# Sign-softmax attention in split float32: the odd query tile's diagonal block in one plain product

### Which function is being tuned?

```python
# layer norm, 16 heads of 128, causal, 4 sequences of 1024 rows of 256; all float32
scores = einsum('bqhd,bkhd->bhqk', rotary(q), rotary(k)) / sqrt(128)
scores = where(causal, scores, 0)
max_v  = max(abs(scores), axis=-1)
sgn    = sign(scores)
attn_w = sgn * exp(sgn * scores - max_v)          # 0 beyond the diagonal
attn   = attn_w / (sum(abs(attn_w)) + 1e-6)
z      = einsum('bkhd,bhqk->bqhd', v, attn)
x      = x + einsum('bqhd,hdm->bqm', z, W_O) + b_O
x      = x + gated_ffn(layernorm(x))              # 256 -> 704 -> 256
```

### What does the change do?

The last key block's weights, those of the odd tile alone, are copied whole in float32 to `wd` by ScalarE, with no low part by VectorE. V's odd row tiles stay whole in float32 in `v_rows`. The block is then one matmul of plain float32 operands and 128 columns, added to the right half of the bank after the other products. The zero columns and the reordering of the blocks go; row tile 7 of V, used only as such a block, is no longer split.

```diff
-        v_sb = sb("v_sb", [P, 2, 2, TILES, 2 * DH], F32R)
+        v_sb = sb("v_sb", [P, 2, 2, TILES - 1, 2 * DH], F32R)
-        wt = sb("wt", [P, 2, 2, TILES, 2 * P], F32R)
+        wt = sb("wt", [P, 2, 2, TILES - 1, 2 * P], F32R)
+        wd = sb("wd", [P, 2, P])
-        vraw = sb("vraw", [P, 2, 2 * DH])
+        v_rows = sb("v_rows", [P, 1 + 2 * (TILES // 2), 2 * DH])
...
+        def v_odd(ring, unit):
+            return 1 + (TILES // 2) * ring + unit
+
+        def v_unit(ring, unit):
+            if unit == TILES // 2 - 1:
+                return v_rows[:, 0:1, :]
+            odd = v_odd(ring, unit)
+            return v_rows[:, 0:odd + 1:odd, :]
+
+        def v_split(ring, part, unit):
+            return v_sb[:, ring, part, 2 * unit:min(2 * unit + 2, TILES - 1), :]
...
             def transposes(tile, it):
-                order = [i] + list(range(i)) if i % 2 else list(range(i + 1))
...
-                        k = order[first + j]
+                        k = first + j
...
             def weigh_values(pr, it):
-                for s in range(2 * p + 2):
-                    key = 2 * p + 1 if s == 0 else s - 1
-                    last = product(zp[:, 0:256],
-                                   [v_sb[:, head // 2 % 2, q, key, DH * (head % 2):DH * (head % 2 + 1)] for q in range(2)],
-                                   [wt[:, pr % 2, q, s, :] for q in range(2)], s == 0, s == 2 * p + 1)
+                ring, cols = head // 2 % 2, slice(DH * (head % 2), DH * (head % 2 + 1))
+                for key in range(2 * p + 1):
+                    product(zp[:, 0:256], [v_sb[:, ring, q, key, cols] for q in range(2)],
+                            [wt[:, pr % 2, q, key, :] for q in range(2)], key == 0, key == 2 * p, check=False)
+                pe.wait_ge(wd_ready, it * ITER_PAIRS + pr + 1)
+                last = nc.tensor.matmul(zp[:, P:2 * P], v_rows[:, v_odd(ring, p), cols], wd[:, pr % 2, :],
+                                        start=False, stop=True, skip_group_check=True)
                 last.then_inc(z_ready, 1)
...
             def v_high(n, ring, unit):                       # ScalarE
                 act.wait_ge(vraw_ready, n + 1)
-                copy(v_sb[:, ring, 0, 2 * unit:2 * unit + 2, :], vraw[:, :, :]).then_inc(v_hi, 1)
+                copy(v_split(ring, 0, unit), v_unit(ring, unit)).then_inc(v_hi, 1)
...
             def wt_high(tile, it):                           # ScalarE
                 for n, first, count in tile_chunks(tile):
-                    at = first + 1 - i % 2
                     act.wait_ge(tp_ready, it * ITER_CHUNKS + n + 1)
-                    copy(wt[:, tile // 2 % 2, 0, at:at + count, P * (i % 2):P * (i % 2 + 1)],
-                         tp[:, n % TP_RING, 0:P * count].rearrange("p (j n) -> p j n", n=P)).then_inc(wt_hi, 1)
+                    bank = tp[:, n % TP_RING, :]
+                    if i % 2 and first + count == i + 1:
+                        count -= 1
+                        copy(wd[:, tile // 2 % 2, :], bank[:, P * count:P * (count + 1)]).then_inc(wd_ready, 1)
+                    copy(wt[:, tile // 2 % 2, 0, first:first + count, P * (i % 2):P * (i % 2 + 1)],
+                         bank[:, 0:P * count].rearrange("p (j n) -> p j n", n=P)).then_inc(wt_hi, 1)
...
             def wt_low(tile, it):                            # VectorE
                 for n, first, count in tile_chunks(tile):
-                    at = first + 1 - i % 2
+                    if i % 2 and first + count == i + 1:
+                        count -= 1
...
-            for r in range(2):
-                for q in range(2):
-                    nc.gpsimd.memset(wt[:, r, q, 0, 0:P].bitcast(F32), 0.0).then_inc(zero_done, 1)
```

More of the change, by code:

```diff
@@ L202, in build @@
         h_hl = [x_[:, 1, 0:HT * HALF].rearrange("p (h n) -> p h n", h=HT) for x_ in (qk_flat, v_flat)]
-        dn_hl = [wt[:, 0, q, 1:1 + HT, :] for q in range(2)]
+        dn_hl = [wt[:, 0, q, 0:HT, :] for q in range(2)]
         raw_flat, swp_flat = [x_[:, :, :].rearrange("p a n -> p (a n)") for x_ in (raw, swp)]
@@ L273, in build @@
         tp_ready = sem("tp_ready")
+        wd_ready = sem("wd_ready")
         wt_hi = sem("wt_hi")
@@ L1078, in rotate_parts, with v_bias @@
                     .then_inc(raw_ready, 1)
-            def v_bias(n, ring, bank=None):
+            def v_bias(n, ring, unit, bank=None):
                 dve.wait_ge(vp_ready, n + 1)
@@ L1084, in v_bias @@
                 for j in range(2):
-                    last = nc.vector.tensor_tensor(vraw[:, j, :], bank[:, 256 * j:256 * (j + 1)],
+                    last = nc.vector.tensor_tensor(v_rows[:, v_odd(ring, unit) if j else 0, :], bank[:, 256 * j:256 * (j + 1)],
                                                    bias_sb[:, ring, 0:2 * DH], ALU.add)
@@ L1090, in v_low @@
                 dve.wait_ge(v_hi, n + 1)
-                at = slice(2 * unit, 2 * unit + 2)
-                low(v_sb[:, ring, 1, at, :], vraw[:, :, :], v_sb[:, ring, 0, at, :]).then_inc(v_lo, 1)
+                low(v_split(ring, 1, unit), v_unit(ring, unit), v_split(ring, 0, unit)).then_inc(v_lo, 1)
             def weights_low(n, pair_ring, chunk, ring):
@@ L1140, in wt_low @@
                 for n, first, count in tile_chunks(tile):
-                    at = first + 1 - i % 2
+                    if i % 2 and first + count == i + 1:
+                        count -= 1
                     dve.wait_ge(wt_hi, it * ITER_CHUNKS + n + 1)
-                    hi, lo = [wt[:, tile // 2 % 2, q, at:at + count, P * (i % 2):P * (i % 2 + 1)] for q in range(2)]
+                    hi, lo = [wt[:, tile // 2 % 2, q, first:first + count, P * (i % 2):P * (i % 2 + 1)] for q in range(2)]
                     low(lo, tp[:, n % TP_RING, 0:P * count].rearrange("p (j n) -> p j n", n=P), hi).then_inc(wt_lo, 1)
@@ L1169, in slot @@
                         dve.wait_ge(bias_in[pair % 2], it * 16 + 16 * (pair // 2 + 1))
-                    v_bias(it * ITER_VP + n, pair % 2)
+                    v_bias(it * ITER_VP + n, pair % 2, unit)
                 if not (last and s + 1 >= SLOTS):
@@ L1213, in first_v_bias @@
             def first_v_bias(unit):
-                v_bias(unit, 0, first_v_bank(unit))
+                v_bias(unit, 0, unit, first_v_bank(unit))
             def first_rotate_parts(c):
@@ L1264, in output @@
                     for k in range(2):
-                        last = nc.vector.tensor_tensor(vraw[:, k, :], tp[:, j, 256 * k:256 * (k + 1)], sdn_sb[:, :], ALU.mult)
+                        last = nc.vector.tensor_tensor(v_rows[:, k, :], tp[:, j, 256 * k:256 * (k + 1)], sdn_sb[:, :], ALU.mult)
                     last.then_inc(y_scaled, 1)
@@ L1268, in output @@
                     rows = res[h][:, 2 * j:2 * j + 2, :]
-                    nc.vector.tensor_tensor(rows, rows, vraw[:, :, :], ALU.add).then_inc(y_done, 1)
+                    nc.vector.tensor_tensor(rows, rows, v_rows[:, 0:2, :], ALU.add).then_inc(y_done, 1)
             body(0, True)
@@ L1302, in _ @@
                 pool.sem_inc(s, depth)
-            for r in range(2):
-                for q in range(2):
-                    nc.gpsimd.memset(wt[:, r, q, 0, 0:P].bitcast(F32), 0.0).then_inc(zero_done, 1)
             nc.gpsimd.memset(eps_sb[:, :], EPS_ATTN).then_inc(zero_done, 1)
-            pool.wait_ge(zero_done, 5)
+            pool.wait_ge(zero_done, 1)
             pool.wait_ge(const_in, 16 * CONSTS)
```

### Where does the old version spend its time?

The page is one execution under the profiler, slowest core; times in us unless marked ns, Lnnn a source line. Parts: engine busy times, 40 slices in busy tenths (PEclk is TensorE's granted clock), DMA queues, the critical chain, the costliest instruction groups (busy, mean ns, idle before and its releaser), DMA issues.

```text
span 2225.6 us, 42900 instructions
## 1 busy us (share of the span) xinstructions
PE 2131.2 (96%) x14336; PEld 1938.7 (87%) x14336; DVE 1883.0 (85%) x4646; ACT 1710.9 (77%) x3655; POOL 1668.8 (75%) x1849
## 2 busy tenths in 40 slices
PE   5999999999999999999999999999999999989998
PEld 4888988888998999988898999988988999978887
DVE  6998989887998989988898999989998899975643
ACT  3888888887888888887888888878888888874332
POOL 3887878887888888877887888878887888862222
PEclk8999999999999999999999999999999999989999
DMA  5332323323322222224222222224222222111000
GB/s 169 108 96 89 93 89 94 101 69 90 101 74 79 79 74 74 77 72 120 60 73 74 70 75 79 79 69 131 77 76 53 70 75 77 37 55 48 20 20 29
DMA packets 76810, 172.16 MB, mean 77 GB/s; under 512 B 11440, under 2 KB 28208, under 8 KB 72496
## 3 DMA queue, kind: packets, MB, share of 16 engines
q1 hardware_dynamic: 76592, 169.43, 26.3%
HBM read 78.16 MB, written 24.12 MB: 46 GB/s over the span
## 4 chain that ended last, share of the span: by engine, by line
PE 70%; DVE 13%; ACT 5%; issue 4%; POOL 4%; DMA 3%; SPq 0%; DVEq 0%; POOLq 0%; ACTq 0%
PE zp L536 22%; PE sc L536 20%; PE mb L536 17%; PE tp L596 7%; DVE e_sb L1106 4%; PE tp L536 3%; DVE raw L1075 3%; DMA swp<-raw 2%; DVE part L1077 2%; POOL swp L1323 1%; DVE acc L1129 1%; ACT zt L788 1%; POOL e_sb L1335 1%; DVE wt L962 1%; ACT sg L811 1%
## 5 line engine op out<-in xcount | busy, mean ns | idle before, releaser
L1335 POOL TENSOR_TENSOR e_sb<-e_sb,sg 128x128 f32<-128x128 f32 (+7 forms) x512 | 693.2, 1354 | 177.2 <-ACT e_sb L817 177.0
L536 PE MATMUL sc<-qk 128*128 128x256 f32 (+2 forms) x2304 | 543.2, 362 | 15.4 <-DVE neg_max L1112 7.3
L536 PE MATMUL zp<-wt,v_sb 128*128 128x256 f32 x3840 | 506.1, 284 | 11.1 <-DVE acc L1129 11.1
L536 PEld LDWEIGHTS zp<-wt,v_sb 128*128 128x128 f32 x3840 | 488.5, 192 | 26.3 <-issue 14.2
L536 PEld LDWEIGHTS sc<-qk 128*128 128x128 f32 x2304 | 374.3, 190 | 58.6 <-DVE neg_max L1112 11.7
L817 ACT ACTIVATE e_sb<-e_sb,neg_max 128x128 f32<-128x128 f32 (+7 forms) x512 | 397.9, 777 | 33.9 <-DVE neg_max L1112 33.7
L962 DVE TENSOR_TENSOR wt<-tp,wt 128x512 fp32r<-128x512 f32 (+3 forms) x768 | 397.7, 546 | 24.8 <-ACT wt L788 18.9
L788 ACT ACTIVATE wt<-tp 128x512 fp32r<-128x512 f32 (+3 forms) x768 | 348.1, 490 | 71.0 <-PE tp L596 67.5
L536 PE MATMUL mb<-xt,wqkv 128*128 128x512 f32 x1512 | 395.2, 397 | 3.6 <-DVE part L1077 3.6
L1106 DVE CUSTOM_DVE_ANT_0 e_sb<-sc,sg 128x128 f32<-128x128 f32 (+7 forms) x512 | 383.2, 748 | 17.8 <-POOL sg L1316 17.1
L1323 POOL TENSOR_TENSOR swp<-swp,part 128x512 f32<-128x512 f32 x256 | 355.1, 1387 | 43.8 <-DVE part L1077 25.7
(11 more groups left out here) (88 smaller groups left out, 2702.8 us busy)
## 6 DMA issues: line engine op xcount, KB each, us to landing
swp<-raw SPq DMA_DIRECT2D x512, 128.0 KB, 2.3
wqkv<-wqkv_kept SPq DMA_DIRECT2D x24, 1536.0 KB, 6.9
wqkv_kept<-wqkv SPq DMA_DIRECT2D x8, 1536.0 KB, 5.1
wo<-wo_kept SPq DMA_DIRECT2D x24, 512.0 KB, 3.3
w_stage<-w_attn SPq DMA_DIRECT2D x32, 256.0 KB, 3.1
bias_sb<-biases SPq DMA_DIRECT2D x32, 130.0 KB, 2.3
xn<-x SPq DMA_DIRECT2D x4, 1024.0 KB, 6.5
wo_kept<-wo SPq DMA_DIRECT2D x8, 512.0 KB, 6.5
```

The source lines that it names most:

```text
L536: last = nc.tensor.matmul(dst, stat[a], mov[c], start=start and n == 0, stop=stop and n == 2, skip_group_check=not check)
L1335: nc.gpsimd.tensor_tensor(e, e, sg_tile(tile), ALU.mult).then_inc(w_ready, 1)
```

### What were the times without the change?

| what | value |
|---|---|
| time, median of 3 (lowest, highest) | 2224.19 us (2223.16, 2229.44) |
| the profiled execution: time, span | 2227.45 us, 2225.6 us |
| mean granted clock of TensorE | 0.991 |
| PE busy (matmuls) | 2131.2 us, 96% |
| PEld busy (weight loads) | 1938.7 us, 87% |
| DVE (VectorE) busy | 1883.0 us, 85% |
| ACT (ScalarE) busy | 1710.9 us, 77% |
| POOL (GpSimd) busy | 1668.8 us, 75% |

### Faster or slower?

Change in run time: -1.2%.

| | before | after |
|---|---|---|
| time, median | 2225.35 us (4 runs) | 2197.45 us (4 runs, 2195.71 to 2203.28) |
| ratio, 95% interval | | 0.9877 [0.9853, 0.9901] |
| the profiled execution's span | 2225.6 us | 2194.5 us |
| PE busy | 2131.2 us | 2097.1 us |
| DVE busy | 1883.0 us | 1854.4 us |

The kernel is 1.2% faster, 27.9 us. TensorE (PE) is busy 34.1 us less, VectorE (DVE) 28.6 us less, ScalarE (ACT) 10.3 us more, and the span of the profiled execution is 31.1 us shorter.

The account below looks back on a forecast made before the run. The prediction took the kernel to be bound by TensorE nearly everywhere. From 2224 us it took 36 us for TensorE's shorter work and added 5 us for a longer wait, giving 2193 us, range 2166 to 2216 us.

Parts of the forecast that it names:

- The price of the plain matmul: Value weighting, each pair: one plain float32 matmul of 128 columns takes 0.22 us, twice a transpose; three removed matmuls took 0.36 us.
- That all of TensorE's saving is on the path: Value weighting on TensorE: each of 256 pairs gains 0.14 us, 36 us in all, since TensorE bounds nearly everywhere.
- That the copies cost nothing or a little: ScalarE and VectorE: ScalarE's 45 us more mostly hidden, VectorE relieved of one block a pair, 5 us lost to waiting.
- a longer wait at the projection bank: TensorE waits 22.5 us for VectorE there; this may grow as TensorE gets earlier, taking 5 us of the gain.
- ScalarE's additional copy: ScalarE, each pair: own copy of 283 ns, last chunk shrinks 596 to 490 ns; 45 us more in all, mostly hidden.
- TensorE's term: Value weighting on TensorE: 0.36 - 0.22 = 0.14 us gained a pair, 36 us over 256 pairs.
- the copies' term: 5 us taken off the gain for TensorE's longer wait for VectorE at the projection bank; no gain from VectorE's relief.

### Why was the prediction right in sum and wrong in two of its parts?

The time, 2197.45 us, lies in the forecast range (2166 to 2216) and 4 us from the forecast 2193. The main cause of the gain is the shorter chain of matmuls: beside 2224.58 us of the kernel before, the kernel took 2217.39 us with the changed copies of ScalarE and VectorE but TensorE's work as long as before, and 2195.94 us with the whole change. So TensorE's shorter work gives 21.5 us of 28.6, and the other 7.2 us come with the copies. The ratio of the whole change in that comparison was 0.9881 [0.9868, 0.9895], that of the copies alone 0.9970 [0.9960, 0.9980]. The two parts are taken in this order; the plain matmul with the old copies was not run.

**The price of the plain matmul: right.** The forecast put it at twice a transpose of the same size, 0.22 us, against 0.36 us for the three matmuls of 256 columns that it replaces; no row of the kernel before had its price. The trace after has 0.22 us for it in the chain, 0.24 in some places. The Trainium skill, "FP8 and Floating Point Precision", section "TensorE Precision Notes", says that true float32 takes four passes through the array. An estimate from that page's figure, four passes of 128 columns at 2.4 GHz (the granted clock was 0.993), is 0.21 us. The 0.22 us of the trace agree with it, though the profile shows two records and not four.

**That all of TensorE's saving is on the path: wrong, and this is the step that failed.** The forecast took 0.14 us from each of 256 pairs, 36 us, because a stretch of the chain of waits read nearly as TensorE alone. TensorE's part was 21.5 us. And where the plain matmul was left out too, 0.22 us a pair or 56 us more, only 29.8 us more came out (2166.17 us). Medians of the four stretches of a head, each from the start of one weighting of values to the start of the next, us:

| kernel | 1st | 2nd | 3rd | 4th |
|---|---|---|---|---|
| before | 6.66 | 7.70 | 7.92 | 7.56 |
| changed copies, TensorE's work as before | 6.51 | 7.71 | 7.92 | 7.56 |
| after | 6.51 | 7.58 | 7.78 | 7.42 |
| after, without the copy to `wd` | 6.52 | 7.58 | 7.78 | 7.42 |
| after, without the plain matmul | 6.52 | 7.34 | 7.56 | 7.21 |
| after, GpSimd's product cut short | 6.52 | 7.57 | 7.78 | 7.42 |
| before, the zeros left out alone | 6.61 | 7.64 | 7.89 | 7.48 |

In three stretches of four the forecast holds to the hundredth: 0.13 to 0.14 us less with the plain matmul, and 0.21 to 0.24 less again without it. In the first stretch TensorE's work does not set the median at all: 6.51 us with the old length of TensorE's work, 6.51 with the new, 6.52 with a fifth of a microsecond less still. Three times 0.135 us in 64 heads are 26 us. The sums over all heads, which also hold those with long waits, give 19.4 us from the second kernel of the table to the third: 5.0, 10.8 and 6.9 us less in the last three stretches and 3.3 us more in the first. (They are sums of one execution each; a second trace of the changed kernel gives 17.0 us, and again over 3 us more in the first stretch.) So a quarter of the 36 us fell where other engines set the pace, and some 5 us more in heads where TensorE waits anyway.

Why the first stretches grew longer in sum can be read from the waits: a TensorE that comes earlier waits longer for GpSimd, whose `e_sb` product the transposes take. The weight loads of the transposes waited for it (us in total, times, longest us) in the kernel before, with the changed copies alone, in the kernel after, and with the plain matmul left out:

```profile
PEld tp L596 <- POOL e_sb L1335: 33.4, 66, 1.9
PEld tp L612 <- POOL e_sb L1351: 29.5, 57, 1.7
PEld tp L612 <- POOL e_sb L1353: 39.1, 68, 2.0
PEld tp L612 <- POOL e_sb L1351: 59.5, 110, 1.8
```

Not all of it is on the path. In the first stretches alone the waits of over 0.3 us add up to 7.7, 3.3 and 8.4 us in the first three of these kernels.

The heads near the median and slower are another case. In 20 of the 64 heads before, and in 19 after, it is VectorE's queue that TensorE waits for in the first stretch (over 0.15 us): the program lets the scores of a tile start only when VectorE has made `neg_max`, the negated row maximum, of the tile two before it. The timeline of the kernel before, from 640 us (`...` for rows left out, here and below):

```profile
640.64 0.15 DVE L1112 TENSOR_SCALAR neg_max<-row_max 128x1 f32<-128x1 f32 x1
...
640.78 0.41 DVE L962 TENSOR_TENSOR wt<-tp,wt 128x256 fp32r<-128x256 f32 x1
...
643.63 0.88 PE L536 MATMUL zp<-wt,v_sb 128*128 128x256 f32 x6
...
644.08 0.74 DVE L1077 SCALAR_TENSOR_TENSOR part<-mb,bias_sb,cos_t 128x512 f32<-128x512 f32 x1
...
644.73 0.14 DVE L1112 TENSOR_SCALAR neg_max<-row_max 128x1 f32<-128x1 f32 x1
...
644.93 1.17 PEld L536 LDWEIGHTS sc<-qk 128*128 128x128 f32 x6 [0.23 <-DVE neg_max L1112]
```

Of the kernel after, from 665 us:

```profile
665.10 0.52 PE L553 MATMUL zp<-wt,v_sb 128*128 128x256 f32 x3
...
665.40 0.74 DVE L1098 SCALAR_TENSOR_TENSOR part<-mb,bias_sb,cos_t 128x512 f32<-128x512 f32 x1
...
666.06 0.14 DVE L1132 TENSOR_SCALAR neg_max<-row_max 128x1 f32<-128x1 f32 x1
...
666.25 1.17 PEld L553 LDWEIGHTS sc<-qk 128*128 128x128 f32 x6 [0.18 <-DVE neg_max L1132]
```

Both times the scores' weight loads stand ready and wait for `neg_max`, which VectorE issues behind the two long rotation steps (the second of them is `part`). From the start of the weighting to the scores are 1.30 us before and 1.15 after. With TensorE's work as before and only the copies changed it is 1.16 us:

```profile
638.02 0.15 DVE L1130 TENSOR_SCALAR neg_max<-row_max 128x1 f32<-128x1 f32 x1
...
638.16 0.27 DVE L981 TENSOR_TENSOR wt<-tp,wt 128x128 fp32r<-128x128 f32 x1
...
641.01 0.88 PE L553 MATMUL zp<-wt,v_sb 128*128 128x256 f32 x6
...
641.98 0.14 DVE L1130 TENSOR_SCALAR neg_max<-row_max 128x1 f32<-128x1 f32 x1
...
642.17 1.17 PEld L553 LDWEIGHTS sc<-qk 128*128 128x128 f32 x6
```

VectorE's relief alone brings this stretch down, and then TensorE's shorter work cannot bring it down again. The relief can be seen: VectorE is busy without a gap from one `neg_max` to the next, 4.09 us before and 3.96 us with the copies changed, and the one instruction in between that got shorter is its low part of the head's second tile, 0.41 to 0.27 us, now without the block that goes to the plain matmul.

In the quickest heads, 26 of 64 before and 27 after, the stretch fell from 6.42 us only to 6.40 us in the chain of waits. The chain of the kernel before:

```profile
1312.39 0.71 PE zp L536 x6
1313.10 0.44 PE tp L596 x4
...
1316.86 0.56 PE tp L596 x5
1317.42 1.39 PE sc L536 x6
1318.81 1.46 PE zp L536 x12
```

In the kernel after, the weighting takes 0.13 us less, but the five transposes of the fifth tile, which meet GpSimd's `e_sb`, take 0.62 us instead of 0.56 (with GpSimd's product cut short 0.55, and the stretch 6.33 us), and the four transposes ahead 0.48 us instead of 0.44. What holds those four stays open.

**That the copies cost nothing or a little: wrong in sign.** The forecast gave VectorE's relief no gain and took 5 us off for a longer wait at the projection bank. That wait grew by 1.3 us in the profile, and the copies gave 7.2 us. ScalarE's additional copy, 271 ns a pair, costs nothing that these runs resolve: without it 2195.75 us, with it 2195.94. VectorE's last chunk of each odd tile is 130 ns shorter (680 to 550 at 512 and 384 columns, and the same at 256 and 128), which sums to 28 us of its busy time. That the last row tile of V is no longer split is no relief that shows: the split of V took VectorE 191.5 us before and 196.8 us with the copies changed alone. And GpSimd's product of a head's second tile is shorter too. That group before, and then with the changed copies alone:

```profile
L1335 POOL TENSOR_TENSOR e_sb<-e_sb,sg 128x256 f32<-128x256 f32 x64 | 69.9, 1093 | 0.4 <-ACT e_sb L817 0.4
```

```profile
L1351 POOL TENSOR_TENSOR e_sb<-e_sb,sg 128x256 f32<-128x256 f32 x64 | 62.3, 974 | 0.5 <-ACT e_sb L833 0.5
```

The sum of the first stretches over all heads fell by 8.8 us with the copies alone, from 435.3 to 426.5, and that of the other three by 1.1 us together, so nearly the whole effect sits in the first. Head by head, some 3.5 us of the 8.8 come from heads in which the scores wait for `neg_max`, and some 4 us from 12 heads with a long wait (over 0.3 us) for GpSimd's `e_sb` in one of the two kernels. The first is VectorE's shorter round, as shown above; whether the second comes from GpSimd's own shorter product, or from chance in which heads are held up, was not tried apart.

**The sum was close because two errors met, and that was luck:** TensorE's term was 14 us too large, and the copies' term was 12 us too small (5 us taken off the gain, 7 us found). The direction and the range did not need the luck: with either error alone the sum would have been 2207 or 2181 us, both in the range.

**Zeros or passes.** With only the zeros left out, in three split products of 128 columns, the kernel took 2215.72 us, ratio 0.9962 [0.9947, 0.9977], 8.7 us less than the kernel before beside it, and a pair's three narrow matmuls about 0.28 us. So halving the columns of a split product is worth 0.08 us of 0.36 on TensorE; the step to one plain product gives another 0.06 us, and only it takes the low part off VectorE.

### What carries over to other kernels?

Cut a periodic schedule into its stretches and ask for each who ends it: "TensorE 96% busy" went with a quarter of the schedule in which a shorter TensorE gained nothing. TensorE's share of the chain over the whole span, 70%, would have warned of it, where the one stretch that was read looked clean. It was still no measure of what comes out: 60% of the 36 us did (21.5 us), and 53% of the 56 us of the plain matmul (29.8 us). And where operands are split in parts to be fast, a small remainder block may be cheaper whole: it costs one slow product but saves the splitting too.

### What did the runs show of the hardware that was not expected?

- A float32r matmul of 128 columns took about 0.09 us in the chain (three in 0.28) and one of 256 columns 0.12 us (24 in 2.88 before): halving the columns saved a quarter of the time, and the group behind took 0.02 to 0.04 us longer.
- A plain float32 matmul of 128x128 by 128 columns took 0.22 us in two records of 0.11 us each, the length of a transpose of a float32 block of the same size.
- GpSimd's product of 128x256 took 974 ns instead of 1093 ns once VectorE's and ScalarE's copies had changed, though its own operands and size had not. It was 974 to 977 ns in every kernel with the changed copies and 1093 ns in both without; which neighbour it meets was not looked into.
- VectorE's subtraction of 128x512 took 680 ns on average from PSUM (`wt`) and 1496 ns with both sources in SBUF (the split of V, 678 to 1757 ns).
